# Two stages of a Mamba block merged into one program per engine, with the first chunk's front moved into the last projection block, and TensorE operands placed at multiples of 256 bytes

### What is the reference?

```python
mod = (silu(c) @ wmod).reshape(1, 6, 1, -1)
sa, ca, ga, sb, cb, gb = (mod[:, i] for i in range(6))
ga = (2 * (ga >= 0) - 1) * maximum(abs(ga), 0.25)      # gb likewise
h = layernorm(x) * (1 + ca) + sa
x = x + ga * mamba2(h)
h = layernorm(x) * (1 + cb) + sb
x = x + gb * ffn(h)

def mamba2(u):                       # D_INNER 1024, 16 heads of 64, state 128
    z, xBC, dt = split(u @ in_proj_w.T)                # 1024 + 1280 + 16 columns
    dt = softplus(dt + dt_bias)
    xBC = silu(conv_b + causal_conv4(xBC, conv_w))
    x, B, C = split(xBC)                               # 1024, 128, 128
    dA = dt * (-exp(A_log));  s = cumsum(dA)           # within a chunk
    # per chunk, per head, with the state carried from chunk to chunk
    y = (tril(exp(s_l - s_s)) * (C @ B.T)) @ (x * dt) + exp(s) * (C @ state)
    state = exp(s_end) * state + (B * exp(s_end - s)).T @ (x * dt)
    y = (y + D_skip * x) * silu(z)
    y = y * rsqrt(mean(y * y) + 1e-5) * norm_w
    return y @ out_proj_w.T

def ffn(x):                          # hidden size 2048
    h = silu(x @ w_gate) * (x @ w_up)
    h = keep_the_2_largest_of_every_4(h)
    return h @ w_down
```

### Which lines change?

Project and scan no longer have blocks of their own: each engine runs its project program and then its scan program within one block. The scan's prologue is gone. What it did for chunk 0 (the decay tables `M`, the product of B and C, the turned x and B, the skip part) is handed to the project stage as `ahead` and placed among the products `j` = 14 to 18 of the last block, on tiles over space that is free by then. Body(0) has fewer steps: as the state is zero there, the products with it are left out, and the new state is a copy. Chunk 1 and 2 are loaded once the last product has read the weights, since their tiles lie where `win_h` and `win_l` were. Placement changes too: small tiles come first, an `edge` tile rounds the right-hand tiles to 256 bytes, and `win_h` is cut so that each of its rows of 2288 or fewer columns starts where wanted. The rows of `win_h` were 2320 x 4 bytes apart. All FFN tiles are placed by address; the two first FFN weight pieces are loaded a chunk earlier. Lines that only change their indentation are not shown.

```diff
+LINE = 256
+FIRST_LOAD = 11
...
@@ class Mixer
+        sb("edge", [P, nc.sbuf_top % LINE // 4])
         self.wo_l = sb("wo_l", [P, CT, D], F32R)
...
@@ build
+        eps = sb("eps", [P, TT])
+        neghalf = sb("neghalf", [P, TT])
+        modcol = sb("modcol", [P, 4, KT])
         ident = sb("ident", [P, P])
...
+        with nc.Block() as block:
...
+            @block.tensor
+            def _(pe):
+                project["tensor"](pe, ahead["tensor"])
+                scan["tensor"](pe)
...
@@ project_stage
-        win_h = sb("win_h", [P, KT, DIN + NH], F32R)
+    win_high = sb("win_h", [P, KT * (DIN - NH) + KT * 2 * NH], F32R)
+    win_h = win_high[:, 0:KT * (DIN - NH)].rearrange("p (k c) -> p k c", k=KT)
+    win_dt = win_high[:, KT * (DIN - NH):].rearrange("p (k c) -> p k c", k=KT)
         win_l = sb("win_l", [P, KT, DIN - NH], F32R)
...
@@ project, sync
+        for n, item in enumerate(made):
+            store(NB - 1, item)
+            if n == FIRST_LOAD:
+                for t in stored:
+                    sp.wait_ge(t, 16 + 16 * (NST // 6))
+                ahead["first"](sp)
+        sp.wait_ge(sem("product_ready"), NB * NJ)
+        ahead["second"](sp)
...
@@ project, vector
-                for k in range(CT // 2):
+        for k in range(CT // 2 - 1):
                     low_weights(k)
+        ahead["skip"](dve)
+        ahead["centre"](dve)
+        low_weights(CT // 2 - 1)
...
@@ project, scalar and tensor, at the end of each j
+                if not has_next and j in ahead:
+                    ahead[j](act)
...
+                if not has_next and j in ahead:
+                    ahead[j](pe)
...
@@ scan, sync
-                for p in range(RING):
-                    sp.wait_ge(sem("y_summed"), (NCH - 1 if (p + 1) * PIECE <= NH * P else NCH) * 2)
+        sp.wait_ge(sem("state_made"), NCH)
+        for p in range(RING):
+            if p == 2:
+                sp.wait_ge(sem("y_summed"), (NCH - 1) * 2)
                     sp.dma_start(raw[:, p, :], w_gu[0, p]).then_inc(sem(f"piece_loaded{p}"), 16)
...
@@ scan, gpsimd, ahead of the bodies
+        pool.sem_inc(sem("state_faded"), 1)
+        pool.wait_ge(sem("table_kept"), 8)
+        pool.wait_ge(sem("conv_step"), NB * NXBC * TAPS)
                 pick_columns(0, 0)
                 pick_columns(1, 1)
-                pool.memset(faded[:, :], 0.0).then_inc(sem("state_faded"), 1)
                 weigh_left(0, 0)
+        pool.wait_ge(sem("product_ready"), NB * NJ)
...
@@ scan, vector, ahead of body(1)
-                dve.memset(state[:, :], 0.0).then_inc(sem("state_made"), 1)
-                mask_cb(0)
                 mask_decay(0, 0, range(4))
+        dve.sem_inc(sem("state_made"), 1)
+        dve.sem_inc(sem("off_scaled"), 1)
+        dve.wait_ge(sem("states_ready"), 1)
+        dve.tensor_copy(state[:, :], pair_flat).then_inc(sem("state_made"), 1)
+        gate_y(0, 0, False)
+        mask_cb(1)
+        mask_decay(1, 1, range(4))
...
@@ scan, scalar
-                decay(0, 0, range(4))
-                keep_x(0, 0)
-                keep_b(0)
-                skip_part(0, 0)
+        act.sem_inc(sem("dx_made"), 1)
+        body(0, 0, False, False, True)
...
@@ scan, tensor, ahead of body(1)
-                segments(0, 0, range(4))
-                cb(0, 0)
-                turn_x(0, 0, True)
-                turn_b(0, 0)
+        pe.sem_inc(sem("off_ready"), 1)
+        pe.wait_ge(sem("x_kept"), 1)
+        segments(1, 1, (0, 1))
+        pe.wait_ge(sem("evacuated"), NB * NJ - 1 + 3)
+        pe.wait_ge(sem("b_kept"), 1)
+        pe.wait_ge(sem("left_weighed"), 1)
+        for n in range(2):
+            last = pe.matmul(pair[:, n, :], btok[:, :], xdl0[:, n * 512:(n + 1) * 512], start=True, stop=True)
+        last.then_inc(sem("states_ready"), 1)
+        pe.wait_ge(sem("evacuated"), NB * NJ + 3)
+        pe.wait_ge(sem("M_ready"), 4)
+        for h in range(NH):
+            y_h_rows = y_flat[(h % 2) * HD:(h % 2 + 1) * HD, h // 2 * P:(h // 2 + 1) * P]
+            ins = pe.matmul(y_h_rows, xtok0[:, h * HD:(h + 1) * HD], M[:, 0, h, :], start=(h % (NH // 2) < 2),
+                            stop=True, skip_group_check=True)
+            if h in (NH // 2 - 1, NH - 1):
+                ins.then_inc(sem("y_summed"), 1)
+        cb(1, 1)
+        segments(1, 1, (2, 3))
+        turn_x(1, 1)
+        turn_b(1, 1)
...
@@ what the last project block calls
+    def load_first(sp):
+        sp.wait_ge(sem("sums_ready"), 1)
+        sp.wait_ge(sem("decays_made"), 3)
+        sp.wait_ge(sem("cols_placed"), 1)
+        load_xbc(sp, 0, 0)
+        load_z(sp, 0, 0)
+
+    def load_second(sp):
+        load_xbc(sp, 1, 1)
+        load_z(sp, 1, 1)
+        sp.wait_ge(sem("xbc_loaded0"), 16)
+        sp.wait_ge(sem("z_loaded0"), 16)
+        load_xbc(sp, 2, 0)
+        load_z(sp, 2, 0)
...
+    def decay_first(act):
+        for g, bank in enumerate(first_banks):
+            act.wait_ge(sem("seg_read"), g + 1)
+            act.activation(M[:, 0, 4 * g:4 * g + 4, :].rearrange("p h l -> p (h l)"), bank, ACT.Exp)\
+               .then_inc(sem("seg_exp"), 1)
...
+    def segments_first(pe):
+        pe.wait_ge(sem("seg_picked"), 1)
+        pe.wait_ge(sem("table_kept"), 8)
+        for g, bank in enumerate(first_banks):
+            pe.matmul(bank, segw[:, 0, :], mx.seg_rows[:, 4 * g:4 * g + 4, :].rearrange("p h l -> p (h l)"),
+                      start=True, stop=True).then_inc(sem("seg_read"), 1)
+
+    def turn_first_x(pe):
+        pe.wait_ge(sem("xbc_loaded0"), 16)
+        pe.wait_ge(sem("seg_exp"), 4)
+        pe.matmul(cb_ps, xbc0[:, CT, :], xbc0[:, CT + 1, :], start=True, stop=True).then_inc(sem("cb_ready"), 1)
...
+    ahead = {"sync": {"first": load_first, "second": load_second},
+             "vector": {"skip": skip_first, "centre": centre_first},
+             "scalar": {15: decay_first, 17: keep_first_x, 18: keep_first_b},
+             "tensor": {14: segments_first, 16: turn_first_x, 17: turn_first_b}}
...
@@ ffn_stage
-        gu_h = sb("gu_h", [P, 4, 2, KT, P], F32R)
-        gu_l = sb("gu_l", [P, 4, 2, KT, P], F32R)
+    gu_h = over("gu_h", [P, 4, 2, KT, P], spaces["tables"], F32R)
+    gu_l = over("gu_l", [P, 4, 2, KT, P], spaces["xraw"], F32R)
+    put = shelf(over, base + RING * PIECE * 4, spaces["xraw"])
```

More of the change, by code:

```diff
@@ L149, in build @@
         g_at = nc.sbuf_base - 2 * HT * D * 4
[L152 to L162, removed]
@@ L163, in build @@
-        ffn_stage(nc, sem, sb, ps, w_gu, w_down, x1_dram, gT_dram, out, modrow, gT_h, gT_l, raw)
+        base = nc.sbuf_base
+        mx = Mixer(nc, lambda name, shape, dt=F32: ctx.enter_context(nc.sbuf_tensor(name, shape, dt, side="right")))
+        project, spaces = project_stage(nc, sem, sb, ps, x, w_in, w_out, conv_w, conv_b, dt_bias, a_log, d_skip,
+                                        norm_w, c, w_mod, xz_dram, ident, upto, after, ones, neghalf, eps, modrow,
+                                        modcol, dt, mx, over, g_at)
@@ new lines, in build, with _ @@
+        raw = over("ffn_raw", [P, RING, PIECE], base)
+        scan, ahead = scan_stage(nc, sem, over, ps, x, xz_dram, x1_dram, gT_dram, ident, upto, ones, neghalf, eps,
+                                 modrow, modcol, dt, mx, gT_h, gT_l, raw, w_gu, base, g_at, spaces)
+        with nc.Block() as block:
+            @block.sync
+            def _(sp):
+                project["sync"](sp, ahead["sync"])
+                scan["sync"](sp)
+            @block.gpsimd
+            def _(pool):
+                project["gpsimd"](pool)
+                scan["gpsimd"](pool)
+            @block.vector
+            def _(dve):
+                project["vector"](dve, ahead["vector"])
+                scan["vector"](dve)
+            @block.scalar
+            def _(act):
+                project["scalar"](act, ahead["scalar"])
+                scan["scalar"](act)
+            @block.tensor
+            def _(pe):
+                project["tensor"](pe, ahead["tensor"])
+                scan["tensor"](pe)
@@ L166, in tile_statistics, with shelf, put @@
+        ffn_stage(nc, sem, over, ps, w_gu, w_down, x1_dram, gT_dram, out, modrow, gT_h, gT_l, raw, base, mx, spaces)
+def shelf(over, at, end):
+    place = [at]
+    def put(name, shape, dt=F32):
+        size = 2 if dt == BF16 else 4
+        for n in shape[1:]:
+            size *= n
+        tile = over(name, shape, place[0], dt)
+        place[0] += (size + 31) // 32 * 32
+        assert place[0] <= end, name
+        return tile
+    return put
 def tile_statistics(dve, sem, tag, blk, x_tiles, stats, mv, idle):
@@ L221, in split_tile, with project_stage @@
     dve.tensor_tensor(low, view, high, ALU.subtract).then_inc(sem(f"{tag}_h_split"), 1)
[L224 removed]
+def project_stage(nc, sem, sb, ps, x, w_in, w_out, conv_w, conv_b, dt_bias, a_log, d_skip, norm_w, c, w_mod,
                   xz_dram, ident, upto, after, ones, neghalf, eps, modrow, modcol, dt, mx, over, steps_at):
```

(183 more changed lines are left out.)

2221 lines of the change are left out of this document (1083 added, 1138 removed).

### Where does the old version spend its time?

The page is one execution under the profiler, slowest core; times in us unless marked ns, Lnnn a source line. Parts: engine busy times, 40 slices in busy tenths (PEclk is TensorE's granted clock), DMA queues, the critical chain, the costliest instruction groups (busy, mean ns, idle before and its releaser), DMA issues.

```text
span 1079.7 us, 14913 instructions
## 1 busy us (share of the span) xinstructions
PE 1018.9 (94%) x4885; PEld 806.0 (75%) x4885; DVE 735.7 (68%) x1142; ACT 434.5 (40%) x793; POOL 125.6 (12%) x178
## 2 busy tenths in 40 slices
PE   5989999997899999999688999999999999999998
PEld 3757888885577767766477888888888888888886
DVE  5955949593677887787446667476774748757466
ACT  3443525364556765675233323232232332323221
POOL 1100040000244334324100000000000000000000
PEclk8999999998899999999889999999999999999999
DMA  7761443225233443344660103020352501202001
GB/s 247 225 194 49 136 158 107 58 69 187 97 134 117 144 165 124 127 162 137 234 215 18 61 0 117 0 81 36 97 175 78 194 0 39 78 0 97 0 1 79
DMA packets 74767, 114.26 MB, mean 106 GB/s; under 512 B 5104, under 2 KB 46064, under 8 KB 74736
## 3 DMA queue, kind: packets, MB, share of 16 engines
q1 hardware_dynamic: 66176, 88.71, 25.0%
q0 software_dynamic: 8560, 25.17, 6.9%
HBM read 78.20 MB, written 35.65 MB: 105 GB/s over the span
## 4 chain that ended last, share of the span: by engine, by line
PE 48%; DVE 2%; ACT 0%; issue 0%; DVEq 0%; ACTq 0%
PE ps L89 16%; PE ps L91 16%; PE ps L90 16%; DVE hs_l L1614 0%; DVE hid L1609 0%; ACT hs_h L1550 0%; DVE hid L1632 0%; DVE gu_l L1564 0%; DVE top L1587 0%; DVE first L1589 0%; DVE low L1588 0%; ACT gu_h L1526 0%; DVE both L1592 0%; DVE acc L1622 0%; ACT mag L1531 0%
## 5 line engine op out<-in xcount | busy, mean ns | idle before, releaser
L89 PE MATMUL ps<-gT_h,gu_h 128*128 128x512 f32 x512 | 201.0, 393 | 10.3 <-DVE gu_l L1564 6.8
L90 PE MATMUL ps<-gT_l,gu_h 128*128 128x512 f32 x512 | 200.4, 392 | 0.0
L91 PE MATMUL ps<-gT_h,gu_l 128*128 128x512 f32 x512 | 200.4, 391 | 0.0
L1632 DVE TENSOR_TENSOR hid<-sg,ps 128x512 f32<-128x512 f32 x64 | 43.9, 687 | 143.8 <-PE ps L91 95.6
L89 PEld LDWEIGHTS ps<-gT_h,gu_h 128*128 128x128 f32 x512 | 97.0, 189 | 31.2 <-issue 7.1
L89 PE MATMUL ps<-hT_h,win_h 128*128 128x512 f32 (+1 forms) x288 | 117.4, 408 | 0.1
L91 PE MATMUL ps<-hT_h,win_l 128*128 128x512 f32 (+1 forms) x288 | 114.3, 397 | 0.0
L90 PE MATMUL ps<-hT_l,win_h 128*128 128x512 f32 (+1 forms) x288 | 114.0, 396 | 0.0
L90 PEld LDWEIGHTS ps<-gT_l,gu_h 128*128 128x128 f32 x512 | 97.0, 189 | 20.3
L91 PEld LDWEIGHTS ps<-gT_h,gu_l 128*128 128x128 f32 x512 | 96.8, 189 | 20.3
L1550 ACT ACTIVATE hs_h<-hid 128x512 fp32r<-128x512 f32 x64 | 39.6, 630 | 169.1 <-DVE hid L1609 92.9
(11 more groups left out here) (205 smaller groups left out, 1751.9 us busy)
## 6 DMA issues: line engine op xcount, KB each, us to landing
xz_scratch<-stage SPq DMA_DIRECT2D x72, 256.0 KB, 2.3
ffn_raw<-w_gu SPq DMA_DIRECT2D x32, 512.0 KB, 3.2
xz<-xz_scratch SPq DMA_DIRECT2D x16, 640.0 KB, 4.7
xz<-xz_scratch SPq DMA_DIRECT2D x16, 512.0 KB, 3.6
ffn_raw<-w_down SPq DMA_DIRECT2D x16, 512.0 KB, 4.1
win_raw<-w_in SPq DMA_DIRECT2D x8, 580.0 KB, 5.8
wm<-w_mod POOLq DMA_DIRECT2D x4, 1024.0 KB, 6.6
xres<-x SPq DMA_DIRECT2D x16, 256.0 KB, 3.0
```

What stands on the lines that cost most here:

```text
L89: pe.matmul(out, lh, rh, start=(start and i == 0), stop=False)
L90: pe.matmul(out, lh, rl, start=False, stop=False)
L91: last = pe.matmul(out, ll, rh, start=False, stop=(stop and i == n - 1))
L1632: dve.tensor_tensor(hid[:, j, :], sg[:, j % 2, :], up_bank[j % 2], ALU.mult)\
```

### What were the times without the change?

| | |
|---|---|
| time, median of 3 runs | 1080.87 us (1079.68 to 1081.03) |
| the profiled execution: its own time, and its span | 1081.31 us, 1079.7 us |
| TensorE (PE) busy | 1018.9 us, 94% of the span |
| VectorE (DVE), ScalarE (ACT), GpSimd (POOL) busy | 735.7, 434.5 and 125.6 us |
| mean granted TensorE clock | 0.978 |
| from 0 to 60 us | PE busy 46.35 us, clock 0.91 |
| from 140 to 250 us, projection | PE busy 110.00 us, clock 1.00 |
| from 250 to 340 us, end of the projection and start of the scan | PE busy 77.44 us, clock 0.91 |
| from 340 to 500 us, scan, by five stretches | PE busy 38.75 of 40, 19.35, 19.29, 19.23 and 19.48 of 20 each, 38.75 of 40 |
| from 500 to 560 us, end of the scan and start of the FFN | PE busy 42.99 us, clock 0.86 |
| from 640 to 1060 us, FFN | PE busy throughout, clock 1.00 |
| load of a chunk's `xz`, 640 KB, from issue to landing | 4.7 us, median of 16 |
| one load of ScalarE's function table (Silu to Exp), at 262.77 us | 1.28 us |

### What did the forecast say?

TensorE, busy 94% of the span, was taken to set the time. The joint's 12.6 us, the projection's 4.8 and the scan's 2.7 made 20.1 us, so 1080.9 - 20.1 = 1060.8 us; predicted 1061, between 1055 and 1069.

### Faster or slower?

The kernel now needs 0.93% less time.

The kernel after takes 1070.97 us, the median of 5 runs (1069.52 to 1071.62), against 1080.87 us before; the ratio is 0.9907, with a 95% interval of 0.9895 to 0.9919. The profiled execution took 1070.95 us, with a span of 1069.4 us (before 1079.7). The change is faster by 0.9%, and the forecast of 1061 us, 1055 to 1069, was for twice that.

A forecast was written before the change was run, and what follows sets the result against it.

The forecast's parts named there:

- the sum: Whole kernel: joint 12.6 us, projection 4.8 us and scan 2.7 us, together a gain of 20.1 us.
- The forecast for the sum: Handover from projection to chunk 1's first product with the state: 10 to 11 us in place of 28.1.
- 12.6 us for the merge: Joint of projection and scan: 28.1 us becomes 10.5, less 5 for chunk 0's work among the last products.
- 7.5 for placement: Pace of matmuls by tile placement: projection gains 4.8 us, scan 2.7 us, FFN stays as it is.
- the 7 ns forecast: Scan's output projection: each of 384 matmuls 0.007 us shorter, 2.7 us in all.
- The two named terms: Last projection block: about 3 us of TensorE for chunk 0's segments and turns, about 2 us held by ScalarE's table changes.

### Why the sum was twice the gain

**The main cause of the gain is the merged handover.** In the kernel before 28.0 us pass from the last projection result to chunk 1's first product with the state, with a granted clock of 0.70; in the kernel after 10.7 us pass. Before, 3.8 us of the 28.0 pass until chunk 0's load is issued, at 263.03, since every engine leaves the block first; 4.7 us until TensorE has it, at 267.73; and 19.5 us are chunk 0's front and body. TensorE is at half clock in 17.1 of the 28.0 us. After, chunk 1's load is issued 1.1 us behind the last product, releases TensorE 4.5 us later, at 268.71, and 5.1 us of chunk 1's front follow. The forecast for the sum was 10.5, so its reason holds: the load can't start before the last product, and its landing is waited for. No run separates the parts of the merge, that is the missing barrier, the front moved ahead and the shorter body of chunk 0. Against it, chunk 0's front moved into the last block, which grew by 6.0 us, from 57.3 to 63.3; since its own matmuls became about 1 us shorter, the front costs 7 us there. 17.3 less 7 is 10.3 us.

That the spans also lie 10.3 us apart is chance: about 3 us of gain by placement and about 3 us lost elsewhere cancel, as told below. A kernel with the merge on the old placement, but with the FFN's operands at multiples of 256, took 1071.8 us (ratio 0.9908, against 0.9907 for the whole change). The equal medians don't mean that placement ahead of the FFN gives nothing. At a mean clock of 0.981 that kernel took 1074.03 us and the kernel after 1070.95 to 1071.62, at 0.984 1071.8 and 1072.39 against 1069.52: 2 to 3 us, from few runs, as much as the traces show in the projection. The rest of the 9.9 us, about 7, is the merge's. The forecast had 12.6 us for the merge and 7.5 for placement.

**Placement in the projection: the mechanism was right, the size too large, and what it was needed for was overlooked.** The prediction charged the projection's distance of 232 ns between starts, against 226.8 in the FFN, to the rows of win_h. With those rows alone put back the distance went from 227.9 to 232.4 ns, so that is shown. (The rows were 9344 bytes apart, 2336 columns, and not the 9280 bytes, or 2320 columns, of the text ahead of the result; the second and the fourth of each product lay 128 bytes past a multiple of 256. Now they are 2304 columns, 9216 bytes, apart, and not 2288.) The prediction took 4.8 us, for all 864 matmuls at 5.5 ns each. The trace gives 2.8 to 3.0, at 4.5 ns: the three later blocks lose 0.9 to 1.1 us each, and the first loses 0.1, as TensorE doesn't set its length. On the kernel before, placement alone gave 4.6 us (1076.69 us, ratio 0.9953), of which 2.8 lie in the projection. What the prediction missed is that the merge moves the FFN's tiles: it said that they keep their remainder by 256 bytes, and they do so only because of the edge tile. The merge with the old placement took 1085.7 us, 0.4% slower than the kernel before, and its FFN 551.6 us in place of 535.9. Moving two of its tiles by 32 bytes brought it to 1071.8 us.

**The scan: forecast 2.7 us less, measured 0.1 more over chunks 2 to 14.** This is the step that failed outright: the prediction turned 384 shorter matmuls into time one for one. The output projection's mean distance of starts did fall, from 233.9 to 230.5 ns, half of the 7 ns forecast, and TensorE's busy time over these thirteen chunks fell from 197.46 to 196.31 us, but their length stayed at 204.2 and 204.3 us. A TensorE that is 97% busy there had been taken for one that sets the pace. The waits say otherwise: TensorE's wait for VectorE's new state grew from 1.9 to 2.7 us in 140 us. With two additions left out, which shortens that VectorE path by 1.15 us per chunk, the wait vanished, and waits of 5.6 us for the normalised output of the chunk before took its place, with the time unchanged at 1070.6 us. So TensorE's own work doesn't set the round alone, and when one path through another engine is shortened another takes its place. Which of them sets the round in the kernel as it stands was not settled.

**The last block: 7 us for chunk 0's front, forecast 5.** The two named terms came out about right: 3 us for TensorE's added matmuls (2.9 by its busy time: 59.2 us in the block when no half clock falls there, against about 56.3 without the front, which is 57.3 less the 1 us of placement), and 2 us for its wait behind ScalarE's tables (2.38 us). What was left out is the clock. Behind the wait TensorE runs 3.4 us at half clock, which costs 1.7 us; the eight turns take 1.91 us there and not 1.04. With the exponentials replaced by a function of the loaded table the wait was 0.95 us, no half clock followed, and the block took 60.4 us, 3.0 less. That the half clock hangs on the length of the wait isn't shown: in the merge on the old placement with two FFN tiles moved TensorE waits 2.31 us, the clock stays whole, and the block takes 62.1 us, 4.8 more than the 57.3 of the kernel before, close to the 5 forecast. The profile shows 1.28 us for each table load, at 251.09 and 254.47. The Trainium skill, in "ScalarE: Activation LUTs", What ACT_TABLE_LOAD costs, measures 1283 ns for the load, which these rows confirm, and about 1380 ns for a drain beside it, of which they show nothing: the first exponential starts at 252.39, 0.02 us behind the load, and the load starts 0.02 us behind the copy before it.

**2.6 us were given back where nothing was forecast.** Chunk 1 takes 16.1 us (before 15.2) and chunk 15 with the change to the FFN 38.9 (before 37.2). Both stretches have 3.4 us of half clock, from 274.9 and from 500.2 us, that the kernel before doesn't have there: in chunk 15 two starts lie 0.43 us apart at 500.64 and 0.23 at 504.10. The change didn't lengthen the work itself. The merge on the old placement took 15.2 and 37.4 us in its execution; with two FFN tiles moved, and everything ahead of the FFN the same, it took 16.2 and 38.9. So this part moves with where the half clock falls, and not with the code alone. It moves between runs of one kernel too: the kernel after took 1070.95 to 1071.62 us in four runs with a mean clock of 0.981 and 1069.52 in the fifth, with 0.984. The Trainium skill, in "TensorE: Matmul & The Clock Gate", What's actually happening, has two clock levels, 2.4 and 1.2 GHz. The traces agree: single clock records are 1.00 or 0.50, and the 0.97 or 0.70 of a stretch is a mean over both.

So of the 9.8 us that the forecast had too many (20.1 against 10.3 by the spans), the scan and its two ends make 5.4, the last block 2.2, the earlier blocks 1.5, and the handover and the FFN 0.7. Of the first two, 2.6 and 1.7 us are half clock in the profiled execution, which another run may have elsewhere or not at all; that much of the miss is chance.

### What carries over to other kernels?

When a change moves tiles, list every matmul operand, weights and moving one, by its remainder at 256 bytes in the new layout, also in stages that the change doesn't mean to touch: here two tiles at 224 bytes cost an FFN 15 us, more than the change gained. A busy share of 97% doesn't say that TensorE sets a loop's length; look whether any wait, however short, recurs in each round, and count a saving on TensorE as zero until it is shown that the round shrinks with it. Work moved into a busy stretch is priced with the queue of the engine that feeds it, table loads included, and with a half clock that may follow the wait. Where stretches of half clock come and go between runs, compare runs of equal mean clock before two equal medians are read as "no difference".

### What did the runs show of the hardware?

- A stationary operand (the one loaded as weights: win_h, gu_h, hs_l) that starts off a multiple of 256 bytes goes with a slower stream of 128x512 matmuls, by 2 to 3%: 232.4 against 227.9 ns from start to start with two of four rows of win_h 128 bytes off, 233.4 against 226.7 with gu_h 224 bytes off. The neighbours of the misplaced pass are slower too: in the down products, where hs_l alone was off, 235.8 ns behind it and 228.1 and 229.3 behind the others, against 226.7 for all three. The Trainium skill, in "SBUF — State Buffer", Operand start alignment, asks for multiples of the element size and says that its runs timed nothing; all placements here obey it, and they differ in time.
- The moving operand seems to count too. In the output projection the stationary operands y_h and y_l lie at multiples of 256 bytes in all kernels. With wo_h and wo_l, the moving ones, 224 bytes off (the kernel before, the merge on the old placement) the distance is 234 ns; with them at a multiple (placement alone, the kernel after) it is 230.1 to 230.5. Other tiles moved along, so this isn't isolated.
- The half clock isn't fixed by the instructions. In the merge on the old placement the wait of 2.31 us in the last block is followed by 3.4 us at 0.50 from 257.7 us; with two FFN tiles moved, and the same wait, the clock is 1.00 over the whole block.
- With all operands at multiples of 256 bytes the distance is 226.7 ns in the FFN. The Trainium skill, in "TensorE: Matmul & The Clock Gate", Wait — 56ns, not 53.3ns?, gives 215.7 ns for back-to-back matmuls of 512 columns. No run here comes to that: each matmul here has a weight load of its own, and no two starts in the FFN's gate and up products from 600 to 1060 us lie closer than 226 ns.
